# The second layer norm of tiles 0 and 1, their gate and their output projection moved ahead of the last score set, on a two-stream retention and feed-forward kernel

**Profile.** The page is one execution under the profiler, slowest core; times in us unless marked ns, Lnnn a source line. Parts: engine busy times, 40 slices in busy tenths (PEclk is TensorE's granted clock), DMA queues, the critical chain, the costliest instruction groups (busy, mean ns, idle before and its releaser), DMA issues.

```text
span 782.2 us, 30931 instructions
## 1 busy us (share of the span) xinstructions
PE 724.7 (93%) x12992; PEld 610.7 (78%) x12992; DVE 607.8 (78%) x2167; ACT 485.0 (62%) x915; POOL 338.3 (43%) x390
## 2 busy tenths in 40 slices
PE   4899999999999999999999999999999999999984
PEld 3777878888787888877888787788887788877763
DVE  5667777787978878788787878878787877879766
ACT  2586656657766557766566665665676555676620
POOL 6432335354544536344452643535353453634432
PEclk9799999999999999999999999999999999999996
DMA  5010000010100101001010001001010010100000
GB/s 164 3 28 3 2 3 3 3 29 3 29 3 2 30 3 30 3 2 30 3 29 3 6 27 29 3 3 30 3 29 2 3 29 3 30 3 16 3 16 27
DMA packets 19481, 13.04 MB, mean 17 GB/s; under 512 B 784, under 2 KB 18576, under 8 KB 19344
## 3 DMA queue, kind: packets, MB, share of 16 engines
q1 hardware_dynamic: 17616, 9.49, 4.2%
q10 hardware_dynamic: 1728, 1.59, 0.6%
HBM read 6.88 MB, written 4.19 MB: 14 GB/s over the span
## 4 chain that ended last, share of the span: by engine, by line
PE 70%; DVE 20%; issue 5%; ACT 3%; DMA 1%; POOL 1%; POOLq 0%; DVEq 0%; ACTq 0%
PE R L453 15%; PE F L495 15%; PE RET L483 8%; PE F L320 4%; DVE Z L768 3%; PE F L312 3%; PE RET L469 3%; PE F L483 3%; PE F L316 3%; DVE gate L996 2%; PE R L320 2%; PE F L313 2%; PE R L312 2%; PE R L316 2%; PE R L313 2%
## 5 line engine op out<-in xcount | busy, mean ns | idle before, releaser
L1142 POOL TENSOR_TENSOR rs<-vv,power 128x4 f32<-128x4 f32 (+1 forms) x144 | 132.0, 923 | 374.5 <-DVE vv L774 345.6
L1009 DVE TENSOR_TENSOR S<-R,con 128x256 f32<-128x256 f32 (+1 forms) x224 | 126.0, 569 | 84.4 <-PE R L453 77.1
L453 PEld LDWEIGHTS R<-qd,kx 32*128 32x128 f32 x4096 | 128.3, 188 | 36.7 <-DVE S L1009 18.7
L453 PE MATMUL R<-qd,kx 32*128 32x128 f32 (+3 forms) x4096 | 141.8, 275 | 7.2 <-DVE S L1009 6.2
L666 ACT ACTIVATE S<-R 128x384 f32<-128x384 f32 x192 | 91.0, 488 | 50.0 <-PE R L453 40.2
L495 PE MATMUL F<-w,hid 128*128 128x128 f32 x992 | 119.0, 278 | 0.0
L495 PEld LDWEIGHTS F<-w,hid 128*128 128x128 f32 x992 | 113.1, 192 | 1.3
L690 ACT ACTIVATE hid<-F,f1bias 128x512 f32<-128x512 f32 x128 | 82.9, 685 | 24.2 <-PE F L316 24.1
L1138 POOL TENSOR_TENSOR X<-X,row 128x512 f32<-128x512 f32 x64 | 81.6, 1274 | 33.8 <-DVE Z L768 33.8
L612 ACT ACTIVATE v_in<-R,pbias 128x512 f32<-128x512 f32 x32 | 22.1, 689 | 106.9 <-PE R L316 106.9
L312 PE MATMUL F<-z_h,w_h 128*128 128x512 f32 x128 | 57.3, 447 | 27.3 <-DVE state_sum L1004 13.7
(11 more groups left out here) (120 smaller groups left out, 1384.8 us busy)
## 6 DMA issues: line engine op xcount, KB each, us to landing
xin<-x_dram SPq DMA_DIRECT2D x16, 256.0 KB, 3.3
out_dram<-OUT SPq DMA_DIRECT2D x15, 256.0 KB, 2.7
w<-ffn_w_dram ACTq DMA_DIRECT2D x2, 512.0 KB, 7.3
wp<-proj_w_dram ACTq DMA_DIRECT2D x1, 512.0 KB, 5.0
row<-rows_dram SPq DMA_DIRECT2D x1, 512.0 KB, 9.5
con<-consts_dram SPq DMA_DIRECT2D x1, 370.0 KB, 5.3
out_dram<-OUT SPq DMA_DIRECT2D x2, 128.0 KB, 1.8
wo_in<-reto_w_dram SPq DMA_DIRECT2D x1, 128.0 KB, 6.2
```

The costliest lines, as they stand in the source:

```text
L453: mm = nc.tensor.matmul(window(R[g][:, 0:S_TILE], c), kx[quad(g), t * CHUNKS + c, :, :], queries, start=True, stop=True, skip_group_check= ...
L1009: nc.vector.tensor_tensor(S[t][:, banks, 0:n], RB[:, banks, 0:n], causal, ALU.mult).then_inc(masked, 1)
L1142: nc.gpsimd.tensor_tensor(dst, src, power[:, 0:dst.shape[1]], ALU.pow).then_inc(done, 1)
```

**Starting point.**

- time, median of 3: 785.0 us (783.69 to 785.58)
- time of the profiled execution: 784.08 us
- its span: 782.2 us
- PE busy: 724.7 us (93%)
- PEld busy (weight loads, overlap PE): 610.7 us (78%)
- DVE busy: 607.8 us (78%)
- ACT busy: 485.0 us (62%)
- POOL busy: 338.3 us (43%)
- chain that ended last: PE 70%, DVE 20%, issue 5%, ACT 3%
- mean granted clock of TensorE: 0.982 of full

**Reference program.**

```python
for i in range(N_LAYERS):                                   # 2 layers
    p = layer_norm(x) @ proj_w[i] + proj_b[i]               # 128 -> 512
    q, k, v, xo = jnp.split(p, 4, axis=-1)                  # 16 heads of 8
    scores = jnp.einsum('bhld,bhmd->bhlm', q, k) * D[None]  # D: causal decay
    ret = jnp.einsum('bhlm,bhmd->bhld', scores, v)          # heads joined again
    ret = ret * jax.nn.silu(xo)
    x = x + ret @ reto_w[i] + reto_b[i]
    h = layer_norm(x)
    x = x + gelu(h @ ffn1_w[i] + ffn1_b[i]) @ ffn2_w[i] + ffn2_b[i]
# then: last layer norm, residual, layer norm, clip(y @ sign(w).T * scale + bias), residual
```

**Modification.**

- TensorE: `retention(1)` runs before score set 3, and the output projection of tiles 0 and 1 right behind set 3. The projection of tiles 2 and 3 still follows `retention(3)`. Retention results lie in two banks by pairs (`RET` for tiles 0 and 1, `F[0]` for tiles 2 and 3; before, three tiles and one), and the first projection writes `F2`.
- VectorE: the gate is built and applied to tiles 0 and 1 before `mask_whole(3)`, and the residual sum, the statistics and moments of tiles 0 and 1 follow that mask, ahead of the gating of tiles 2 and 3. The gating of the last part is now of two tiles (before, one). At the start of the next turn only tiles 2 and 3 are left, and the normalisation stands ahead of the decayed keys.
- TensorE projects v before k, and runs the transposes of `Z2` ahead of those of v and k.
- Key copies: VectorE copies heads 0 and 1 of the first two tiles, then heads 0 to 2 of the last two; ScalarE copies head 3 whole and head 2 of the first two tiles. Before, VectorE copied heads 0 to 2 whole and ScalarE head 3.
- The sign product, its bias sum, the last normalisation and GpSimd's output work move to other places in the turn; so do tanh, the copy of v and the normalisation of the input on ScalarE. Tanh reads `xo_in` from SBUF.

```diff
--- before.py
+++ after.py
@@ -381,7 +380,9 @@
                 def by_token():
 
                     pe.wait_ge(proj_out, r.count(2, 1))
-                    transposes(R[2], v_in).then_inc(tm_t, 1)
+                    if r.past():
+                        pe.wait_ge(gated_ok, r.count(2, 0))
+                    transposes(RET, v_in).then_inc(tm_t, 1)
                     pe.wait_ge(kd_ok, r.count(1, 1))
                     transposes(R[1], kd).then_inc(tm_t, 1)
 
...
@@ -402,7 +403,9 @@
                             pe.wait_ge(z1_lok, f.count(1, 2) if has_r else f.count(1, 1))
                             if has_r:
                                 pe.wait_ge(sum_out, f.count(1, 1))
-                            if tail is not None:
+                        if n == 1 and tail is not None:
+                            pe.wait_ge(z4_tok, tail.group(1, 1))
+                            if not has_r:
                                 pe.wait_ge(yb_ok, tail.group(1, 1))
                         if n >= 2:
                             pe.wait_ge(gelu_ok, f.count(HC, n - 1))
...
@@ -439,14 +442,15 @@
                 def scores(t):
                     if t == 0:
                         pe.wait_ge(kx_act, r.count(1, 1))
-                        pe.wait_ge(kx_dve, r.count(1, 1))
+                        pe.wait_ge(kx_dve, r.count(2, 1))
                         pe.wait_ge(qd_ok, r.count(1, 1))
                         pe.wait_ge(kt_ok, r.count(1, 1))
-                        pe.wait_ge(vt_ok, r.count(1, 1))
-                        pe.wait_ge(tanh_ok, r.count(1, 1))
+                        pe.wait_ge(proj_out, r.count(2, 2))
                     else:
                         pe.wait_ge(masked, r.count(MASKS, 2 * t))
                         pe.wait_ge(copied, r.count(COPIES, 2 * t))
+                    if t == PAIR:
+                        pe.wait_ge(kx_dve, r.count(2, 2))
                     for c in range(CHUNKS):
                         for g in range(QUAD):
                             queries = qd[quad(g), t, c * CHUNK:].rearrange("p (b n) -> p b n", n=CHUNK)
...
@@ -457,14 +461,13 @@
                 def earlier_tiles(t):
 
                     if t == 0:
-                        if r.past():
-                            pe.wait_ge(res1, r.count(2, 0))
+                        pe.wait_ge(vt_ok, r.count(1, 1))
                         if r.past(PHASES):
                             pe.wait_ge(state_ok, r.count(1, 1 - PHASES))
-                    if t == TILES - 1 and has_f:
+                    if t == PAIR and has_f:
                         pe.wait_ge(res2, f.count(2, 1))
-                    dst = F[0] if t == TILES - 1 else RET
-                    opens = t in (0, TILES - 1)
+                    dst = (RET, F[0])[t // PAIR]
+                    opens = t % PAIR == 0
                     for g in range(QUAD):
                         nc.tensor.matmul(dst[quad(g), t * P:(t + 1) * P], state[quad(g), ly, st, t, :],
                                          qd[quad(g), t, :], start=opens, stop=False, skip_group_check=True)
...
@@ -497,32 +500,32 @@
                     if t % PAIR == PAIR - 1:
                         mm.then_inc(ffn2_done, 1)
 
-                def output_projection():
-
-                    for h, dst in enumerate((RET, R[OUTS - 1])):
-                        pe.wait_ge(gated_ok, r.count(2, h + 1))
-                        for t in range(h * PAIR, (h + 1) * PAIR):
-                            mm = nc.tensor.matmul(dst[:, t * P:(t + 1) * P], gated[:, t, :], wo[:, ly, :],
-                                                  start=True, stop=True, skip_group_check=True)
-                        mm.then_inc(reto_done, 1)
-
-
-
-                if has_r:
+                def output_projection(h):
+
+                    pe.wait_ge(gated_ok, r.count(2, h + 1))
+                    if h == 0 and has_f:
+                        pe.wait_ge(res2, f.count(2, 2))
+                    dst = (F2, R[OUTS - 1])[h]
+                    for t in range(h * PAIR, (h + 1) * PAIR):
+                        mm = nc.tensor.matmul(dst[:, t * P:(t + 1) * P], gated[:, t, :], wo[:, ly, :],
+                                              start=True, stop=True, skip_group_check=True)
+                    mm.then_inc(reto_done, 1)
+
+                if has_r:
+                    project(r, 2)
                     project(r, 1)
-                    project(r, 2)
                 if tail is not None:
                     z4_transposes(tail)
                 if has_r:
                     project(r, 3)
                 if has_r and has_f:
                     whole_sums()
-                if has_r:
-                    by_token()
-                if tail is not None:
-                    last_product(tail)
                 if has_f:
                     z2_transposes()
+                if tail is not None and not has_r:
+                    last_product(tail)
+                if has_r:
+                    by_token()
                 if has_r and not has_f:
                     other_biases()
                 if has_f:
@@ -539,24 +542,28 @@
                         ffn2(t)
                 elif has_f:
                     ffn2_by_quarter()
+                if tail is not None and has_r:
+                    last_product(tail)
+                if has_r and not has_f:
+                    pe.wait_ge(prep, PREP_ALL)
+                    pe.wait_ge(prep_pool, PREP_POOL)
                 if has_r:
                     scores(2)
                     earlier_tiles(0)
                     earlier_tiles(1)
                     earlier_tiles(2)
                     retention(0)
+                    retention(1)
                     scores(3)
-                    retention(1)
+                    output_projection(0)
                     retention(2)
-                if has_r and not has_f:
-                    pe.wait_ge(prep, PREP_ALL)
-                    pe.wait_ge(prep_pool, PREP_POOL)
-                if has_r:
                     earlier_tiles(3)
+                    if tail is not None:
+                        pe.wait_ge(yb_ok, tail.group(1, 1))
                     if not r.final:
                         z1_transposes(r.after(1))
                     retention(3)
-                    output_projection()
+                    output_projection(1)
                     if not r.final:
                         project(r.after(1), 0)
 
...
@@ -631,24 +640,28 @@
 
                 def tanh():
 
-                    nc.scalar.activation(th[:, :, :], by_tile(R[OUTS - 1]), ACT.Tanh, scale=0.5,
-                                         bias=hbias[:, ly:ly + 1]).then_inc(tanh_ok, 1)
-
-                def keys(j):
-
-                    if j == KX_DVE:
-                        act.wait_ge(kd_ok, r.count(1, 1))
-                        if r.past():
-                            act.wait_ge(scored, r.count(TILES, 0))
-                    ins = nc.scalar.activation(kx[:, :, j, :], kd[:, :, :].rearrange("p t (c n) -> p (t c) n", c=CHUNKS),
-                                               ACT.Copy, scale=con[:, C_JM + j:C_JM + j + 1])
-                    if j == QUAD - 1:
-                        ins.then_inc(kx_act, 1)
+                    act.wait_ge(proj_out, r.count(2, 2))
+                    nc.scalar.activation(th[:, :, :], xo_in[:, :, :], ACT.Tanh, scale=0.5).then_inc(tanh_ok, 1)
+
+                def keys(j, tiles):
+
+                    k = kd[:, 0:tiles, :].rearrange("p t (c n) -> p (t c) n", c=CHUNKS)
+                    return nc.scalar.activation(kx[:, 0:tiles * CHUNKS, j, :], k, ACT.Copy,
+                                                scale=con[:, C_JM + j:C_JM + j + 1])
+
+                def last_head_keys():
+                    act.wait_ge(kd_ok, r.count(1, 1))
+                    if r.past():
+                        act.wait_ge(scored, r.count(TILES, 0))
+                    keys(QUAD - 1, TILES)
+
+                def third_head_keys():
+                    keys(QUAD - 2, PAIR).then_inc(kx_act, 1)
 
                 def values():
 
                     act.wait_ge(tm_t, r.count(2, 1))
-                    nc.scalar.activation(vt[:, :, :], by_tile(R[2]), ACT.Copy).then_inc(vt_ok, 1)
+                    nc.scalar.activation(vt[:, :, :], by_tile(RET), ACT.Copy).then_inc(vt_ok, 1)
 
                 def keys_by_token():
                     act.wait_ge(tm_t, r.count(2, 2))
...
@@ -691,19 +704,18 @@
                                          bias=f1bias[:, fly * HC + n:fly * HC + n + 1]).then_inc(gelu_ok, 1)
 
                 if has_r:
+                    input_normalise(r)
                     projection(r, 2)
                 if tail is not None:
                     last_transposed(tail)
                 if has_r:
-                    for j in range(KX_DVE, QUAD):
-                        keys(j)
                     projection(r, 3)
-                    values()
                 if has_f:
                     z2_high()
```

(161 more changed lines are left out.)

**Forecast.** TensorE, busy 93% of the span, was taken to bound the kernel. Terms: 785 - 26.8 (norm's wait) - 4.5 (smaller waits) + 17 (second gating) + 6.5 (early gating) = 777 us, range 768 to 788; faster 0.70.

**Outcome.** Run time stayed within half a per cent, down by 0.41%.

The changed kernel takes 781.28 us (median of 7 runs, 781.01 to 783.31) against 785.0 us (783.69 to 786.39) for the kernel before. The ratio is 0.9959, with a 95% interval of 0.9944 to 0.9974: faster by 0.41%, where 1.0% was forecast. The span of the profiled execution went from 782.2 to 779.3 us, the mean granted clock is 0.984 (before 0.982), and TensorE executes the same 12992 matmuls. Five of the seven runs had a granted clock of 0.984 and took 781.01 to 781.37 us; the two at 0.979 and 0.980 took 783.01 and 783.31 us.

A forecast was written before the change was run, and what follows sets the result against it.

The forecast's parts named there:

- The wait ahead of the feed-forward goes: Before the feed-forward's first product: the waits on z_h and state_sum, 26.8 us over 32 turns, go nearly whole.
- A new wait ahead of the second output projection: Between retention(3) and the second projection: only the gating of two tiles, about 0.55 us a turn, 17 us in all.
- The early gating of tiles 0 and 1 makes TensorE wait: Behind tanh, gate and sometimes the last normalisation: gaps of 0.1 us in most turns, 0.6 in some, 6 to 7 us.
- Smaller waits give back 4 to 5 us: TensorE's smaller waits on score masks and on z_l shrink, giving back 4 to 5 us in all.
- only idle time can be won: On TensorE, busy 93% of the span: the change can win only idle time between matmuls; moved matmuls cost the same.
- The way to a slower kernel: VectorE falls behind around set 3, both gatings wait 1 and 0.8 us a turn: 793 us; chance of slower 0.17.
- the early half: Half of the second norm done in the turn before; counted with the reordering toward removing the 26.8 us wait.

The follow-up runs named there:

- both projections last: Changed kernel with both output projections after retention(3) again and the early half of the norm undone, other parts kept: 773.28 us, ratio 0.9856.

**Why the prediction was right in its direction and wrong in its size.**

**The wait ahead of the feed-forward goes (26.8 us).** Right. TensorE waited up to 1.1 us a turn there, on z_h (the second norm's high part) or on the state's sum, and no such wait is left.

**A new wait ahead of the second output projection, about 0.55 us a turn, 17 us.** Right: 0.55 us in every turn, 17.7 us. Nothing stands on TensorE between the last retention product and the gating of tiles 2 and 3, where before the projection of the first tiles covered it.

**The early gating of tiles 0 and 1 makes TensorE wait 0.1 us in most turns and 0.6 us in some, 6 to 7 us.** This step failed. It was 11.8 us: nothing or 0.2 to 0.3 us in most turns, and 1.36 us in one turn of every step. In that turn the gate, a VectorE operation of 0.68 us, took 1.67 us beside GpSimd's input copy (1.27 us). The estimate took VectorE's queue at the durations that its operations have alone. With the input copy held back until tiles 0 and 1 were gated (and GpSimd's output work behind it), and nothing else changed, the gate took 0.69 us, that wait 0.39 us, and the kernel 775.12 us. That is 0.9880 of before against 0.9959, or 6.2 us, and more than the whole miss of 4.3 us: 777 us had been forecast and 781.28 us came.

The sign was there to be seen. The 0.68 us is the median, read at a place where GpSimd did nothing (412.24 us, ahead of score set 0). Before the change 14 of the 32 gates took 1.75 us or more, among them this one beside GpSimd's output sum:

```profile
436.05 1.33 POOL L1197 TENSOR_TENSOR OUT<-YC,U 128x512 f32<-128x512 f32 x1
436.17 1.76 DVE L996 SCALAR_TENSOR_TENSOR gate<-th,xo_in 128x512 f32<-128x512 f32 x1
...
439.25 0.98 PE L453 MATMUL R<-qd,kx 32*128 32x128 f32 x28 [0.21 <-DVE S L1009]
```

There it cost TensorE some 0.2 us ahead of score set 1. The change moved the gate next to a wait with no slack.

**Smaller waits give back 4 to 5 us, and only idle time can be won.** The size was slightly low, the place wrong. By the spans the gain is 2.9 us = 26.8 - 29.5 + 5.6, so the rest gave 5.6 us. But TensorE's time outside busy grew, from 57.5 to 60.4 us, and 5.8 us came out of its busy time. Beside the terms forecast, the early gating is 5.3 us worse, the second wait 0.7 us worse and the rest 1.1 us better.

**The way to a slower kernel, both gatings waiting 1 and 0.8 us a turn.** It did not come: the two waits were 0.37 us (11.8 us over 32 turns) and 0.55 us. The 793 us given for it does not follow from the other terms either; with 1.8 us in each of 32 turns they add up to 811 us.

**Main cause of the measured outcome.** The change is two changes of opposite sign. With only the early output projection, gating and second norm of tiles 0 and 1 undone, and the rest kept (norm ahead of the decayed keys, its transposes ahead of theirs, v before k, key copies by halves, the later gate and the moved tail), the kernel took 773.28 us, 0.9856 of before. So the rest gives 11 us, and the early part takes back 8 us of it. The early part adds 29.5 us of waits for gated tiles, and saves 9.1 us of waits for the second norm, 5.3 us for the last mask and 7.2 us of busy time. GpSimd's copy costs in both: with the early part in place, holding it back gained 6.2 us; without the early part the gate still took 1.67 us beside it, and in that turn TensorE waited 0.68 us for the mask behind the gate. The prediction counted the early half among what removes the norm's wait; it had not asked what the reordering at the head of the turn gives by itself.

**What stays open.** The parts at the head of the turn were not separated from one another. The two good edits (copy held back, both projections last) were not run together, and their gains need not add.

**What to carry to other kernels.**

When the gap ahead of an engine closes because half of its input is made earlier, price the making too: each piece moved ahead of the bounding engine's work needs its own cover, and here two uncovered gatings (0.55 us in every turn, 1.36 us in every fourth) cost more than the gap they closed. Before an operation of VectorE is put on a tight path, look at its longest duration and not at its median, and at what GpSimd does at the new place. Where a wait is covered by moving work, follow what that work feeds: with the transposes of the next phase's first norm moved behind the last retention product, the second gating was covered, but the chain through z_l began later, and the kernel took 782.74 us, no less than the 781.28 us without the cover.

**What the runs showed of the hardware.**

A VectorE operation that starts inside a GpSimd one can stand still until that ends, however small it is. In the changed kernel the four-element `minus` took 1.22 us, from 442.91 to 444.13, and GpSimd's sum beside it ended at 444.12 (0.17 us is usual); it did so in 7 turns. The gate ended 0.55 us behind GpSimd's copy. It holds the other way round too: the one-element GpSimd operation behind the copy took 0.64 us, from 446.83 to 447.47, and the gate ended at 447.42; with the copy held back it took 0.20 us.

The Trainium skill, page "SBUF — State Buffer", section "Who interferes with whom", says that VectorE and GpSimd share one pair of SBUF ports as an exclusive lock, and that a VectorE operation with two SBUF inputs contends for it with a GpSimd operation that reads SBUF, as does one in a 2-port mode; which of the two waits is a matter of who issued first. By that rule the gate (inputs `th` and `xo_in`, both in SBUF), issued behind the copy, waits, and the trace agrees, with 1.67 us against 0.69 us. So does what was not held: the last mask, whose one input is in PSUM, took 1.48 us at 447.80, beside GpSimd's output sum, the time it has without GpSimd at work. Whether `minus`, which has one SBUF input, ran in a 2-port mode no run here shows.

Holding back GpSimd's work does not remove the overlap, it chooses which operation meets it: with the bias sum held back too, GpSimd's output sum met the two-element operation ahead of z_l, which took 1.12 us instead of 0.17 us and cost 0.7 us in each of two turns of a step.
